# A two-layer decoder kernel: the pace of the score maxima in the cached cross-attention goes from 1.25 to 1.18 pair tiles for each half tile of keys, with new step tables

**Profile.** One profiled execution on the slowest core, in us unless ns is written; L12 is line 12 of the kernel. 1 busy time (PEld: TensorE's weight loads), 2 busy tenths in 40 slices (PEclk: granted clock), 3 DMA queues, 4 the chain that ended last, 5 costly groups with the idle time before them and its releaser, 6 DMA issues.

```text
span 422.4 us, 7479 instructions
## 1 busy us (share of the span) xinstructions
PE 377.4 (89%) x2863; PEld 196.0 (46%) x2863; DVE 282.1 (67%) x627; ACT 241.4 (57%) x416; POOL 38.7 (9%) x39
## 2 busy tenths in 40 slices
PE   7978986899998999899997889787999999999887
PEld 3654633435785767656664434412232223222346
DVE  5466645843376653586469547799579999959376
ACT  1525564385324426375776554476777775687845
POOL 3940020000000100010001200021000000020020
PEclk9999999999999999999999989959999999999999
DMA  7900000000000000300100010000000000000001
GB/s 246 369 5 15 2 0 2 0 1 2 2 0 5 11 2 22 114 4 1 40 14 2 2 38 13 3 1 2 12 14 12 2 13 2 0 2 2 0 2 50
DMA packets 9143, 10.86 MB, mean 26 GB/s; under 512 B 3835, under 2 KB 8085, under 8 KB 8725
## 3 DMA queue, kind: packets, MB, share of 16 engines
q1 hardware_dynamic: 9109, 10.39, 7.6%
HBM read 7.45 MB, written 0.52 MB: 19 GB/s over the span
## 4 chain that ended last, share of the span: by engine, by line
PE 65%; DVE 20%; ACT 10%; issue 3%; POOL 0%; DVEq 0%; ACTq 0%
PE one L896 7%; PE one L645 6%; DVE Mn L1177 5%; PE one L503 4%; PE one L260 3%; PE pair L910 3%; PE one L610 3%; PE one L910 3%; PE one L967 2%; PE one L508 2%; PE one L519 2%; PE one L876 2%; PE pair L697 2%; DVE Mp L1177 2%; PE one L982 2%
## 5 line engine op out<-in xcount | busy, mean ns | idle before, releaser
L1635 ACT ACTIVATE big<-one 128x512 f32<-128x512 f32 (+1 forms) x112 | 59.2, 600 | 23.0 <-PE one L610 22.7
L1177 DVE TENSOR_REDUCE Mn<-pair 128x2 f32<-128x1024 f32 x56 | 66.3, 1218 | 5.0 <-PE pair L596 4.7
L645 PE MATMUL one<-big,vst 128*32 128x512 f32 (+1 forms) x320 | 44.4, 627 | 1.9 <-ACT PT L1616 1.6
L1889 POOL TENSOR_TENSOR rstd<-veps,neghalf 128x4 f32<-128x4 f32 x12 | 12.2, 1018 | 250.1 <-DVE veps L1104 250.1
L896 PEld LDWEIGHTS one<-params,big 128*128 128x128 f32 x256 | 30.5, 192 | 5.0 <-issue 4.6
L610 PE MATMUL one<-qst,kw 64*128 64x512 f16 x92 | 29.1, 403 | 3.8 <-ACT big L1635 1.9
L1502 DVE TENSOR_TENSOR big<-one,params 128x512 f32<-128x512 f32 x32 | 21.8, 688 | 16.0 <-PE one L950 15.6
L896 PE MATMUL one<-params,big 128*128 128x128 f32 x256 | 31.3, 276 | 0.0
L1487 DVE TENSOR_TENSOR big<-one,big 128x512 f32<-128x512 f32 x24 | 15.4, 685 | 19.3 <-PE one L929 19.3
L596 PE MATMUL pair<-kw,qst 64*128 64x512 f16 x112 | 25.7, 398 | 2.3 <-DVE Mn L1177 1.5
L1848 ACT ACTIVATE big<-big 128x512 f32<-128x512 f32 x32 | 20.1, 628 | 11.2 <-DVE big L1502 11.0
(11 more groups left out here) (319 smaller groups left out, 773.8 us busy)
## 6 DMA issues: line engine op xcount, KB each, us to landing
kw<-kst SPq DMA_DIRECT2D x64, 32.0 KB, 1.8
params<-par_dram SPq DMA_DIRECT2D x1, 1408.0 KB, 13.9
params<-par_dram SPq DMA_DIRECT2D x1, 1116.0 KB, 9.3
params<-par_dram SPq DMA_DIRECT2D x1, 1024.0 KB, 11.1
params<-par_dram SPq DMA_DIRECT2D x1, 904.0 KB, 6.7
halves<-half_dram SPq DMA_DIRECT2D x1, 800.0 KB, 7.8
params<-par_dram SPq DMA_DIRECT2D x1, 526.0 KB, 14.7
X<-x_dram SPq DMA_DIRECT2D x2, 256.0 KB, 3.0
```

The costliest lines, as they stand in the source:

```text
L645: mm = pe.matmul(t.ap[32 * g:32 * g + 32], window(vst[0:nk, b, k], 4 * g + s), big[0:nk, 2 * buf + g // 2], start=first, stop=last)
L1177: v.tensor_reduce(dst, src, AX.X, ALU.max).then_inc(t.drained, 1)
L1635: a.activation(big[0:nk, 2 * buf + i], t.ap[0:nk], ACT.Exp, scale=SCALE).then_inc(t.drained, 1)
```

**Old kernel.**

| what | us |
|---|---|
| median of three runs (lowest, highest) | 425.2 (424.9, 427.0) |
| the profiled execution, its own time | 424.15 |
| its span in the trace | 422.4 |
| TensorE busy | 377.4 (89%) |
| VectorE busy | 282.1 (67%) |
| ScalarE busy | 241.4 (57%) |

**Computes.**

```python
x = x + _L0_attn_ref(_layernorm(x), ...)                  # block 0: self-attention, one head
x = x + _L0_xattn_ref(_layernorm(x), ctx_1024, ...)       # block 1: 77 keys, 16 heads
x = x + _L0_ffn_ref(_layernorm(x), ...)                   # block 2: 8 experts, top 2
x = x + _L1_attn_ref(_layernorm(x), ...)                  # block 3: retention, 16 heads
x = x + _L1_xattn_ref(_layernorm(x), ctx_1024, ...)       # block 4: 77 + 512 keys, 16 heads
x = x + _L1_ffn_ref(_layernorm(x), ...)                   # block 5

# block 4
k = jnp.concatenate([past_k, k_new], axis=1); v = jnp.concatenate([past_v, v_new], axis=1)
scores = jnp.einsum('bhqd,bhkd->bhqk', qh, kh) / np.sqrt(hd)
scores = jnp.where(key_valid[None, None, None, :], scores, NEG)
attn = jax.nn.softmax(scores, axis=-1)
out = jnp.einsum('bhqk,bhkd->bhqd', attn, vh)
return out.transpose(0, 2, 1, 3).reshape(B, T, C) @ wo.T + bo
```

**Change tried.** One constant sets how many pair tiles of maxima go with each half tile. At 1.25 the 70 pair tiles are spread over half tiles 0 to 55, at 1.18 over 0 to 59. All step tables are new. In `AWAKE` an entry of two matmuls goes and one of six comes.

```diff
     ("pe", "rise"): (
...
-    ("pe", 4, 0): (4, 0, 1, 0, 0, 3, 0, 0, 0, 2, 0, 0, 0, 0, 3, 0, 2, 1, 0, 0, 2),
-    ("pe", 4, 1): (0, 0, 0, 0, 0, 0, 2, 1, 0, 0, 0, 0, 0, 2, 1, 1, 0, 0, 0, 0, 0, 0, 0, 2, 0, 0, 3, 0, 1),
-    ("pe", "close"): (10, 0, 0, 0, 0, 0, 0, 1, 0, 0, 0, 0, 1, 3),
+    ("pe", 4, 0): (7, 0, 0, 0, 1, 0, 1, 0, 0, 1, 0, 0, 0, 0, 3, 0, 3, 0, 0, 0, 2),
+    ("pe", 4, 1): (0, 0, 0, 0, 0, 0, 2, 1, 0, 0, 0, 0, 0, 3, 0, 1, 0, 0, 0, 0, 0, 0, 0, 0, 0, 2, 2, 0, 1, 0, 1),
+    ("pe", "close"): (9, 0, 0, 0, 0, 0, 0, 0, 0, 1, 1, 0, 1, 2, 0, 1),
...
 AWAKE = {
...
-    "e", 1): 4, ("ov", "b", 3): 4, ("stq", "b", 1, 0): 1, ("xT", 0, 0): 22, ("xT", 0, 1): 4, ("xT", 4, 1):
-    2, ("xT", 5, 1): 19
+    "e", 1): 4, ("ov", "b", 3): 4, ("stq", "b", 1, 0): 1, ("xT", 0, 0): 22, ("xT", 0, 1): 4, ("xT", 5, 0):
+    6, ("xT", 5, 1): 19
...
-        MAX_PACE = 1.25
+        MAX_PACE = 1.18
```

More of the change, by code:

```diff
@@ L90 @@
     ("pe", "rise"): (
[9 rows of a table removed]
-    ("dve", "rise"): (
[3 rows of a table removed]
[L104 to L107, removed]
[9 rows of a table added]
+    ("dve", "rise"): (
[3 rows of a table added]
+    ("dve", 2, 1): (5, 0, 0, 3, 0, 0, 1, 0, 0, 0, 0, 0, 5, 5, 0, 0, 1, 5),
+    ("dve", 3, 0): (1, 0, 1, 3, 0, 0, 0, 3, 6, 0, 1, 0, 0, 1),
+    ("dve", 3, 1): (0, 0, 0, 0, 0, 4, 2, 0, 1, 1, 2, 0, 13, 0, 3, 0, 1),
+    ("dve", 4, 0): (2, 1, 2, 2, 0, 1, 0, 1, 0, 3, 0, 0, 0, 0, 3, 1, 2, 0, 1),
     ("dve", 4, 1): (
-        0, 0, 0, 0, 0, 0, 2, 1, 0, 0, 0, 0, 0, 1, 0, 0, 2, 0, 0, 0, 0, 1, 0, 0, 0, 0, 1, 2, 1, 0, 1, 0, 0,
-        0, 1, 0, 0, 0, 0, 0, 1),
-    ("dve", "close"): (1, 0, 0, 0, 3, 0, 1, 0, 0, 0, 1, 2, 0, 0, 0, 0, 0, 6),
+        0, 0, 0, 0, 0, 0, 2, 1, 0, 0, 0, 0, 0, 1, 0, 0, 0, 0, 1, 1, 0, 0, 0, 0, 0, 0, 4, 0, 1, 0, 1, 0, 0,
+        0, 0, 0, 0, 1, 0, 0, 1),
+    ("dve", "close"): (1, 0, 0, 0, 3, 0, 0, 0, 1, 0, 1, 2, 0, 0, 1, 0, 0, 1, 4),
     ("act", "rise"): (
[3 rows of a table removed]
[L116 to L119, removed]
[3 rows of a table added]
+    ("act", 2, 1): (0, 1, 0, 0, 2, 0, 0, 0, 0, 1, 0, 0, 6, 0, 0, 0, 1, 3),
+    ("act", 3, 0): (3, 0, 0, 2, 1, 0, 1, 10, 2, 4, 0, 1),
+    ("act", 3, 1): (3, 1, 0, 0, 0, 2, 2, 0, 3, 0, 3, 0, 17, 1, 0, 0, 1),
+    ("act", 4, 0): (1, 0, 1, 1, 3, 0, 0, 0, 0, 5, 0, 0, 0, 0, 3, 0, 6, 0, 0, 0, 3),
     ("act", 4, 1): (
-        0, 0, 0, 0, 0, 0, 1, 3, 0, 0, 0, 1, 0, 1, 1, 0, 0, 0, 0, 0, 0, 0, 1, 0, 0, 0, 0, 0, 0, 0, 1, 1, 0,
-        0, 0, 1, 0, 0, 1, 0, 1),
-    ("act", "close"): (5, 1, 1, 0, 0, 2, 2, 0, 0, 0, 1, 2, 3, 0, 0, 1),
+        0, 0, 0, 1, 0, 0, 0, 2, 0, 0, 2, 0, 0, 1, 0, 1, 0, 0, 0, 0, 0, 0, 0, 1, 0, 0, 0, 1, 0, 0, 0, 0, 0,
+        1, 0, 0, 0, 1, 1, 1),
+    ("act", "close"): (5, 1, 1, 0, 0, 2, 0, 0, 1, 1, 1, 1, 2, 0, 0, 2),
 }
```

**Predicted.** While maxima run, VectorE and TensorE were taken to share the limit, with TensorE nearly full afterwards too. The sum was 425.2 - 1.5 - 1.2 + 1.0 + 0.7 = 424.2 us, range 421.5 to 427.5.

**After the run.** The edit cost 1.7% of the run time.

The kernel after took 433.89 us (median of four runs) against 425.7 us for the kernel before, a ratio of 1.0174 with a 95% interval of 1.0144 to 1.0205: slower by about 7.4 us. The ratio leaves out the slow one of the four runs (438.03 us at a granted clock of 0.961), which is why the medians lie further apart. The profiled execution's span is 431.2 us, 8.8 us longer than that of before. On the page, the groups that answer to the earlier trace rows have hardly changed in busy time.

A forecast was written before the change was run, and what follows sets the result against it.

The forecast's parts named there:

- thinner maxima relieve a full VectorE: While maxima run: 0.07 fewer pair tiles for each of 56 half tiles relieve VectorE by 4.3 us, counted as 1.5 us gained.
- TensorE waits once for job 1's maxima: Half tile 8, at the transpose: TensorE waits for a reduction of 0.79 and the joining of 0.23, about 1.0 us, once.
- The forecast's way to a slower kernel: At job 1's maxima: VectorE two reductions behind (3.4 us), constant matmuls counting fully, no gain: 429.7 us; slower by over 0.5%: 0.22.
- this wait stands by itself: The wait for job 1's maxima in half tile 8 entered the sum as a separate term of plus 1.0 us.
- four more half tiles with two exponentials cost nothing on ScalarE: Four more half tiles get exponentials in two pieces: about 0.06 us more for each half tile, taken as nothing.
- the constant matmuls, six in and two out, cost 0.7 us on a full TensorE: Four more constant matmuls net, at 0.275 us each, are 1.1 us on a full TensorE, of which 0.7 was counted.
- the new tables gain 1.2 us: The new tables elsewhere were taken as a gain of 1.2 us, the least certain term, resting on no row.

**Why the prediction was wrong.**

The main cause is the pace itself. With only the pace set to 1.18 the kernel took 433.03 us, a ratio of 1.0165 (1.0118 to 1.0211) to the kernel before; the whole change gave 1.0174. The new tables are a second cause that largely overlaps with it: with all of them at the old pace the ratio was 1.0127 (1.0087 to 1.0167). Dealt out more thinly, the maxima come so late that TensorE has to wait for VectorE. TensorE's idle time in the cached attention rose from 11.2 to 18.0 us with the pace alone and to 16.3 us in the kernel after, while its busy time rose by less than 1 us. Its waits for the reductions and joinings of maxima went from 2.8 to 9.2 and 8.9 us, and with the new tables at the old pace they were 5.2 us.

In what follows the cached attention is cut at the transposes of each job's maxima: the first stretch ends with those for job 1, the sixth with those for job 6, and the third to fifth are the middle ones.

Point by point:

- **That thinner maxima relieve a full VectorE, for a gain of 1.5 us: this step failed.** The three middle stretches did get 1.0 us shorter, in the kernel after and with the pace alone. But there TensorE's busy time fell by 1.4 us, as its matmuls for three pair tiles went too, and its idle time rose from 3.8 to 4.2 us; with a head start for the maxima on top of the pace alone the same stretches, again with fewer pair tiles than before, were 1.1 us longer than before. So relief of VectorE gave TensorE no time back. And a pair tile taken from there is only moved. The sixth and seventh stretches got two more each and went from 13.82 and 13.00 us to 15.16 and 15.25: VectorE still had maxima to reduce there beside the last block's statistics and the shift of the next job's queries. Of the seventh's 2.25 us the new tables at the old pace have 0.8 as well. When only the end of the maxima was put four half tiles later, at the old pace up to there, the kernel lost 0.35% (0.09 to 0.62%), with 1.4 us more in the last of those two stretches.
- **That TensorE waits once for job 1's maxima, 1.0 us: the mechanism was right, the size was not.** The wait was 2.23 us in the kernel after and 2.97 us with the pace alone, against 0.56 us before. The forecast counted the last reduction and the joining, at 0.79 and 0.23 us; the joining took 0.44. It left out what stood ahead in VectorE's queue: the four normalising steps of the other sequence (1.10 us), and with the pace alone the end of two reductions too (about 0.6 us). With the pace alone the stretch up to those transposes grew by 2.7 us. The next grew by 2.0 us at a clock of 0.89, which isn't shown to follow from the wait. The forecast's way to a slower kernel, VectorE two reductions behind, is close to this wait. It came only to 429.7 us, as it had no term for the later jobs and none for new tables that lose.
- **That this wait stands by itself, a term that can be added or taken away, does not hold in the kernel after.** A head start for the maxima, on top of the pace alone, took the wait back to 0.56 us and the time from 433.03 to 430.41 us. In the kernel after the same head start took the wait to 0.56 us as well, but the kernel got slower, 435.51 us. TensorE then waited 3.42 us for a bank of maxima further ahead, while VectorE was in the retention block's last steps, so the first stretch stayed at 21.10 us (21.27 without the head start); and the middle stretches were 2.2 us longer.
- **That four more half tiles with two exponentials cost nothing on ScalarE held.** In the kernel after four single ones (one bank each) took 2.06 us and five wide ones (two banks) 4.93, so two singles (1.03 us) against a wide one (0.99) is still about 0.05 us for a half tile.
- **That the constant matmuls, six in and two out, cost 0.7 us on a full TensorE failed, on the good side.** With the old list of constant matmuls the kernel after took 433.19 us, the same ratio (1.0171 against 1.0174) within some 0.4%, and the stretch that loses the six was 0.12 us shorter. By the trace they fill a wait for the normalised rows.
- **That the new tables gain 1.2 us failed by its sign.** No row stood behind that gain. From the kernel before, the new tables of the first part ("rise") alone lose 0.31% (0.04 to 0.59%), and the later tables with the new list 0.66% (0.44 to 0.89%). On top of the new pace the later tables lose nothing that can be told (1.0147 in the kernel after with the first part's old tables put back, 1.0165 with the pace alone).

What stays open is an exact division of the 7.4 us. The parts don't add: with all new tables left in, undoing the pace gave back only about 2 us (ratio 1.0127). Why the middle stretches gain with one dealing at the pace of 1.18 and lose with another isn't shown either. Pace and tables lengthen the same first stretch (18.72 us before, 21.39 with the pace, 20.04 with the tables, 21.27 with both), where TensorE and VectorE wait for each other; that what one takes the other can't take again is a reading of these four numbers, and no run tests it.

**What to carry to other kernels.**

Work that one engine does ahead for another has a deadline, the place where its result is used. A slower pace has to be checked against each of these places, with all that stands in the queue of the engine that finishes it, and not against that engine's average load. Spreading work more thinly helps only if the stretch that receives it has room on every engine: here three pair tiles fewer in the middle gave 1.0 us, and four more in the sixth and seventh stretches went with 4.0 us more there (with the pace alone). Step tables tuned for one pace belong to it, and a repair that helped with one set of tables (a head start, 2.6 us) did harm with another.

**What the runs showed of the hardware.**

TensorE's clock fell to half speed at different places in executions of nearly the same program. From 58 to 76 us the kernels before and after run the same instructions in the same order, 0.6 us apart, with TensorE busy 2.81 and 2.54 of the last 4 us. In one the clock stayed at 1.00, in the other it fell from 2.4 to 1.2 GHz near 76 us and was back near 86; the stretch up to the sixth normalising step took 3.7 us longer. The fall came at that place with the first part's old tables too (in the kernel after with only those put back; that stretch took 2.3 us longer than before), and stayed away with the new ones (alone in the kernel before), so the order doesn't decide it by itself. Each of the eleven traces of this case has at least one such fall ahead of the cached attention: near 76 us in three, near 136 in six, and between 248 and 264 in four. On this the Trainium skill's page "TensorE: Matmul & The Clock Gate" (section "Part 1: The HAM clock gate (the "warmup" mystery)") says that the monitor of activity runs freely and doesn't start with the kernel, so that where the clock changes varies from run to run. The traces agree in that the place varies, though what decided it in any one execution isn't shown. A profile of one execution can thus put some 3 us of a difference in the wrong place.
